# Scale and shift of the later modulations computed by GpSimd, and 52 more zero products on TensorE

## The chip, the cores and the metric

The kernel runs on the 8 cores of one Trainium2 chip. Each core takes one of the 8 batch elements; the cores do not exchange data. The metric is the device time in microseconds (us) of the slowest core. In this document PE is TensorE, DVE is VectorE, ACT is ScalarE, POOL is GpSimd and SP is SyncE, whose queue issues all transfers.

## The reference, cut to what matters

Four transformer layers follow each other on `x` (256 tokens by 256 features). Each has self attention, cross attention to a context of 77 rows, and a feed-forward part. Ahead of each of them the token vectors are normalised and then modulated by a scale and a shift that depend on the condition vector of the batch element:

```python
def _adaln(x, c, lw, lb, gw, gb, bw, bb):                 # layer 0
    g = (c @ gw + gb)[:, None, :]
    bt = (c @ bw + bb)[:, None, :]
    return _ln(x, lw, lb) * (1.0 + g) + bt
def _ada_ln(x, t, W, b):                                   # layer 1, three times
    scale, shift = jnp.split(t @ W + b, 2, axis=-1)
    return xn * (1.0 + scale) + shift
# layers 2 and 3, six parts of one product, for the three norms of the layer
mod = jax.nn.silu(time_emb) @ Wmod + bmod
sh1, sc1, sh2, sc2, sh3, sc3 = jnp.split(mod, 6, axis=-1)
h = _ln(x, ln1_w, ln1_b) * (1 + sc1[:, None, :]) + sh1[:, None, :]
```

Layers 0 and 3 have a weight and a bias of the norm beside the modulation, layers 1 and 2 have none. The kernel folds both into one `gain` and one `shift` per feature: gain = (1 + scale) * w, shift = (1 + scale) * b + moved; without w and b they are 1 + scale and moved.

## The kernel before, in words

**Stages.** The 12 sublayers are stages with the letters a to l: a, b, c are self attention, cross attention and feed-forward of layer 0, and so on. Tokens are handled in two tiles of 128 (tok 0 and 1). Every fp32 value that feeds a product is split in a high and a low fp16 part, and a product is three matmuls (L584 to L586): high*high, high*low, low*high. ACT makes the high parts, DVE or POOL the low ones by a subtraction.

**Order.** Each engine runs a list written out by hand: `PE_TEXT`, `ACT_TEXT`, `DVE_TEXT`, `POOL_TEXT`. A name like `Ta204` on PE is operation T (the turning, i.e. transposition, of probabilities), stage a, number 2, token tile 0, and the result goes to PSUM bank 4. S are scores, W the weighing of values, R the turning of heads, O the output projection, H the turning of the normalised tokens; q, k, v, K, V, f, g, u are projections; x, y, z rotations. On DVE, M takes maxima, T, R, H, v and so on make low parts or sums, and `m1.2` reduces chunk 2 of the modulation of layer 1. Engines wait on semaphores only, so what stands behind a waiting operation in its list waits too.

**Zero products.** `Z606` in `PE_TEXT` means six matmuls of a 128x512 tile of zeros into bank 6 (`keep_clock`, L664). Their result is never used. For banks 0 to 5 they first wait until the bank's last user has been read; for banks 6 and 7 (outputs) until the last sum has been copied.

**Weights.** SP brings 70 chunks of 128x1024 fp32 through five slots of `staging`, in the order of `plan_chunks`. A weight chunk is cast by ACT (L933) and its low part made by POOL (L1545, `c10` in `POOL_TEXT` is chunk 10); POOL then frees the slot. A modulation chunk is multiplied by the condition on POOL (L1555, `m1.2`), and DVE sums it (`reduce_mod`, L1393) and frees the slot.

**Gain and shift.** Behind the last reduction of a modulation DVE calls `gains` (L1398 to L1417): bias added (L1401), then gain and shift in two or three more small operations (L1410 to L1417), on tiles of 2 to 12 columns. It is called five times: for layer 0 norm 1 near 13 us, for layer 0 norm 2 (`m0.1`, at 42 us), layer 1 (`m1.2`, 99 us), layer 2 (`m2.2`, 176 us) and layer 3 (`m3.2`, 263 us). Their readers are `hidden_of` on DVE (L1199) and `high_hidden` on ACT (L952), which wait on `mod_ready` as `mods_needed` says. The value of 42 us is first read in stage c (from about 120 us), the others in stages d, g and j. POOL also raises the variance to the power -1/2 ahead of every stage (`P`, L1567), makes the low part of the turned queries (`X`, L1576), and takes one step of the context's norm (`x3`, L1605).

Of the kernel before, what the change touches and what calls it, by code (L numbers as in the profile page):

```python
# [100 lines left out]
Z606 qa000 ka001 ka012 xa003 ya004 qa105 ya010 ka101 xa102 ka113 qa015 Sa0041 ya100 ya112 qa113 va011 Sa2045 xa113  # L101
Z602 va111 xa014 va000 Ta003 Ta102 Ta204 Z601 va100 Ta305 Sa4032 Wa004 Z603 Ra000 Ta404 Wa103 Sa0151 Oa00 Ra100
Ta503 Sa6024 Oa10 Ta010 Ta115 Nb001 Wa203 Sa2115 Ra202 Ta603 Wa010 Ta704 Oa20 Ta212 Sa4110 Ta315 Z704 Ra014 Z703
Sa6102 Wa301 Kb103 Ta415 Ta514 Ra301 Oa01 Wa110 Ta614 Oa30 Ta712 Wa211 Ra110 Kb005 Ra211 Vb104 Wa312 Oa11 Hb0050
zb103 Ra312 Z601 Oa21 zb001 Oa31 qb004 qb102 Vb000 xb005 Hb0131 Z601 xb104 Z606 Sb002 Sb105 Z603 qb010 qb114 Sb301
# [10 lines left out]
Of01 Of11 Of21 Of00 Of31 Of10 Of20 Of30 Z001 Hg0104 Z213 Hg0021 kg015 qg010 vg014 kg001 vg002 qg005 Z604 Sg0101
Sg4124 Z613 Tg013 Tg115 Sg2110 Tg412 Z601 Tg513 Sg6145 Wg010 Tg212 Tg311 Sg2003 Wg214 Tg611 Tg715 Sg0040 Wg112 Tg201
Tg303 Wg315 Tg004 Sg6025 Rg013 Wg101 Tg100 Sg4042 Og01 Tg601 Tg703 Wg005 Tg404 Z601 Tg500 Z601 Hh0152 Z605 Wg201
Wg304 qh010 Rg003 Z602 Sh0125 Sh2114 Og00 Z701 Th010 Z705 Th113 Th212 Hh0015 Th314 Z702 Wh113 Wh212 Wh314 qh001
Wh015 Z703 Rh010 Z701 Sh2042 Sh0035 Z704 Oh01 Th201 Th300 Kk004 Th002 Vk003 Wh201 Wh300 Th105 Z601 Wh001 Hi0120  # L120
Wh105 Z604 Rh003 fi015 Oh00 fi111 Z705 Hi0002 Oi01 Oi11 Oi21 fi003 Oi31 fi105 Z602 Oi00 Hj0110 Oi10 Z202 Oi20 Oi30
kj012 vj013 qj015 Z704 Hj0001 Z709 kj002 qj005 vj003 Z603 Sj2101 Sj4025 Z610 Tj214 Tj313 Sj0001 Z603 Tj404 Tj505
Sj4123 Wj110 Tj004 Tj101 Sj2002 Wj205 Tj411 Tj513 Sj6052 Wj004 Tj201 Tj300 Z601 Sj6145 Wj213 Tj601 Tj702 Sj0135
Wj100 Tj612 Tj714 Wj301 Tj013 Rj000 Tj111 Z604 Oj00 Wj015 Wj312 Z703 Rj013 Hk0001 Z704 Oj01 qk004 Z604 Sk2052 Sk0030
Hk0114 Z604 Tk205 Z603 qk011 Wk204 Tk305 Tk002 Z601 Sk0143 Wk301 Z601 Tk105 Wk000 Sk2121 Tk014 Z601 Wk100 Tk115
# [52 lines left out]
c6 Xa00 c7 c8 Xa10 m0.1 c10 c11 c12 c13 Xa11 x3 Xa01 c14 c15 c16 c17 m1.0 c18 c19 c20 Pb00 c21 m1.1 c25 c26 Pb01 c27  # L178
Xb00 m1.2 Xb10 c28 Xb01 Xb11 c29 c30 c31 Pc00 c32 c33 c34 c35 Pc01 c36 c37 c38 Pd00 c39 c40 Pd01 c41 c42 c43 c44
m2.0 c45 c46 m2.1 c50 m2.2 c51 c52 c53 c54 Pe00 m3.0 Pe01 Pf01 Pf00 c55 c56 c57 Pg01 m3.1 Pg00 c58 m3.2 c62 Ph01  # L180
Ph00 c63 c64 c65 Pi01 Pi00 Pj01 c66 c67 Pj00 c68 c69 Pk00 Pk01 Pl00 Pl01
# [141 lines left out]
def build(nc, A, out, vec_at):  # L323
    with ExitStack() as ctx:
# [826 lines left out]
        def _(dve):  # L1151
# [246 lines left out]
            def gains(layer, group, n_groups):  # L1398

                cuts = slice(4 * group, 4 * group + 4 * n_groups)  # L1400
                nc.vector.tensor_tensor(mod_sum[:, layer, cuts], mod_raw[:, layer, cuts], col(f"mod_b{layer}", 4 * group,  # L1401
                                        4 * n_groups), ALU.add).then_inc(mod_step, 1)
                dve.wait_ge(mod_step, 2 * GAINS.index((layer, group)) + 1)
                m = mod_sum[:, layer, cuts].rearrange("p (n two d) -> p n two d", two=2, d=DT)
                scale, moved = (m[:, :, 0], m[:, :, 1]) if layer < 2 else (m[:, :, 1], m[:, :, 0])
                g, s = gain[:, layer, group:group + n_groups], shift[:, layer, group:group + n_groups]
                if f"ln_w{layer}" in V:
                    w, b = [col(f"ln_{x}{layer}", 2 * group, 2 * n_groups).rearrange("p (n d) -> p n d", d=DT)
                            for x in "wb"]
                    nc.vector.scalar_tensor_tensor(g, scale, 1.0, w, ALU.add, ALU.mult)  # L1410
                    t = mod_tmp[:, layer, group:group + n_groups]
                    nc.vector.scalar_tensor_tensor(t, scale, 1.0, b, ALU.add, ALU.mult).then_inc(mod_step, 1)
                    dve.wait_ge(mod_step, 2 * GAINS.index((layer, group)) + 2)
                    nc.vector.tensor_tensor(s, t, moved, ALU.add).then_inc(mod_ready, 1)
                else:
                    nc.vector.tensor_scalar(g, scale, 1.0, None, ALU.add).then_inc(mod_step, 1)
                    nc.vector.tensor_copy(s, moved).then_inc(mod_ready, 1)  # L1417
# [318 lines left out]
```

## Time and profile before

| what | value |
|---|---|
| median of 3 runs | 412.85 us (411.52 to 418.11) |
| the profiled execution's own time | 411.26 us |
| its span on the slowest core (core 4) | 409.3 us |
| spans of the 8 cores | 405.6 to 409.3 us |
| PE busy, share of the span | 362.5 us, 89% |
| DVE busy | 317.4 us, 78% |
| ACT busy | 294.4 us, 72% |
| POOL busy | 170.4 us, 42% |
| zero products (L664) | 218 matmuls, 62.6 us of busy time |
| mean granted clock of TensorE, core 4 | 0.978 |

The span runs from the first to the last instruction of the slowest core; the time of the execution is 1.96 us more. Busy time of PE counts each matmul from its start to its modelled end, and consecutive matmuls overlap, so that the sum of their durations is more than the time they hold the engine. The distance between the starts of two matmuls tells what one costs. An idle time in brackets behind a row is the time that the engine stood before it, and what ended the wait.

### The profile page before, as it was taken

What the parts mean: (1) busy time and instruction counts of PE and PEld (TensorE: products, weight loads), DVE (VectorE), ACT (ScalarE), POOL (GpSimd) and SP (SyncE); (2) the same over time, 40 slices, a digit from 0 to 9 for tenths busy, and PEclk for the clock granted to TensorE, in tenths of its full rate; (3) what the DMA queues carried; (4) which work ended last, traced back from release to release, by engine and by line L of the source; (5) the groups of instructions that cost most, each with busy time, mean ns of one, the idle gap of its engine ahead of it and who ended that gap; (6) DMA issues with size and microseconds to landing.
All of it is one profiled execution on the core that took longest, in us unless ns stands there. A gap on an engine that the chain in (4) does not pass through costs nothing.

```text
span 409.3 us, 11449 instructions; the slowest of 8 cores (405.6 to 409.3 us)
## 1 busy us (share of the span) xinstructions
PE 362.5 (89%) x4312; PEld 264.4 (65%) x4312; DVE 317.4 (78%) x758; ACT 294.4 (72%) x729; POOL 170.4 (42%) x116
## 2 busy tenths in 40 slices
PE   0999689999989899989998997998888988998997
PEld 0664366766768687668777885466666764665666
DVE  4779998999974668999688666999774558997952
ACT  1567499776997997986575583797793777966853
POOL 2499764797479589762000058200060260000000
PEclk9999899999998999999999998999996999999999
DMA  6984662442836646463000015620030000000000
GB/s 150 294 256 119 172 195 98 123 139 75 287 105 206 198 119 187 141 198 117 2 2 2 3 55 130 156 76 2 2 105 2 2 0 2 2 2 2 2 2 27
DMA packets 11781, 38.42 MB, mean 94 GB/s; under 512 B 1303, under 2 KB 2768, under 8 KB 11728
## 3 DMA queue, kind: packets, MB, share of 16 engines
q1 hardware_dynamic: 11728, 37.69, 30.8%
q8 instruction: 36, 0.59, 0.6%
q14 instruction: 17, 0.14, 0.1%
HBM read 37.42 MB, written 0.26 MB: 92 GB/s over the span
## 4 chain that ended last, share of the span: by engine, by line
PE 41%; DVE 23%; ACT 13%; POOL 9%; issue 6%; DMA 4%; SPq 2%; DVEq 0%; ACTq 0%; POOLq 0%
PE bank L584 9%; PE bank L586 7%; PE bank L585 7%; PE bank L664 5%; DVE turned L1158 5%; PE bank L817 5%; DVE neg_max L1350 5%; POOL ff_w L1545 4%; DMA staging<-in_w 4%; ACT probs L1065 4%; PE bank L786 2%; POOL self_w L1545 2%; PE bank L861 2%; ACT ff_w L933 1%; ACT L1115 1%
## 5 line engine op out<-in xcount | busy, mean ns | idle before, releaser
L1065 ACT ACTIVATE probs<-bank,neg_max 128x256 f32<-128x256 f32 (+1 forms) x256 | 83.3, 413 | 19.1 <-DVE neg_max L1350 18.3
L1567 POOL TENSOR_TENSOR rstd<-var_eps,minus_half 128x1 f32<-128x1 f32 x24 | 13.1, 549 | 150.6 <-DVE var_eps L1170 149.1
L1158 DVE TENSOR_TENSOR turned<-bank,turned 128x512 f16<-128x512 f32 (+1 forms) x96 | 63.8, 681 | 5.6 <-ACT turned L1076 5.1
L664 PE MATMUL bank<-zeros 128*128 128x512 f16 x218 | 62.6, 403 | 0.0
L1350 DVE TENSOR_REDUCE neg_max<-bank 128x2 f32<-128x512 f32 (+1 forms) x96 | 57.0, 612 | 5.7 <-PE bank L803 2.1
L817 PE MATMUL bank<-ident,probs 128*128 128x128 f32 (+1 forms) x384 | 56.3, 280 | 5.3 <-DVE ff_w L1256 3.5
L1076 ACT CAST turned<-bank 128x512 f16<-128x512 f32 (+1 forms) x96 | 54.5, 592 | 5.5 <-PE bank L817 5.0
L817 PEld LDWEIGHTS bank<-ident,probs 128*128 128x128 f32 (+1 forms) x384 | 42.5, 144 | 12.6 <-ACT probs L1065 5.4
L1545 POOL TENSOR_TENSOR cross_w<-staging,cross_w 128x1024 f16<-128x1024 f32 (+1 forms) x21 | 43.8, 2085 | 15.3 <-ACT cross_w L933 13.4
L1545 POOL TENSOR_TENSOR self_w<-staging,self_w 128x1024 f16<-128x1024 f32 x18 | 38.3, 2128 | 28.0 <-ACT self_w L933 27.6
L1545 POOL TENSOR_TENSOR ff_w<-staging,ff_w 128x1024 f16<-128x1024 f32 x18 | 38.3, 2130 | 15.6 <-ACT ff_w L933 14.4
L1158 DVE TENSOR_TENSOR tall<-bank,tall 128x256 f16<-128x256 f32 (+1 forms) x50 | 24.9, 503 | 12.6 <-ACT tall L1054 6.9
L664 PEld LDWEIGHTS bank<-zeros 128*128 128x128 f16 x218 | 21.3, 103 | 19.0 <-issue 8.2
L584 PE MATMUL bank<-hidden,ff_w 128*128 128x128 f16 x160 | 29.7, 229 | 0.0
L585 PE MATMUL bank<-hidden,ff_w 128*128 128x128 f16 x160 | 29.6, 229 | 0.0
L586 PE MATMUL bank<-hidden,ff_w 128*128 128x128 f16 x160 | 29.5, 228 | 0.0
L584 PE MATMUL bank<-hidden,self_w 128*128 128x128 f16 x160 | 27.7, 219 | 1.5 <-DVE hidden L1158 1.3
L584 PEld LDWEIGHTS bank<-values,turned 128*128 128x128 f16 x256 | 21.6, 96 | 9.9 <-issue 8.9
L933 ACT CAST self_w<-staging 128x1024 f16<-128x1024 f32 x20 | 20.9, 1047 | 9.6 <-DMA staging<-in_w 9.2
L585 PE MATMUL bank<-hidden,self_w 128*128 128x128 f16 x160 | 27.7, 219 | 0.0
L586 PE MATMUL bank<-hidden,self_w 128*128 128x128 f16 x160 | 27.7, 219 | 0.0
L1555 POOL TENSOR_TENSOR staging<-staging,cond 128x1024 f32<-128x1024 f32 x10 | 23.5, 2355 | 7.7 <-DMA staging<-in_mod_w 6.5
(203 smaller groups left out, 1118.7 us busy)
## 6 DMA issues: line engine op xcount, KB each, us to landing
staging<-in_w SPq DMA_DIRECT2D x58, 512.0 KB, 5.7
staging<-in_mod_w SPq DMA_DIRECT2D x11, 512.0 KB, 4.3
x<-in_x SPq DMA_DIRECT2D x1, 256.0 KB, 2.7
staging<-in_w SPq DMA_DIRECT2D x1, 256.0 KB, 4.3
out_dram<-x SPq DMA_DIRECT2D x2, 128.0 KB, 1.7
cond<-in_cond SPq DMA_DIRECT2D x1, 128.0 KB, 5.6
cos_t<-in_cos_t SPq DMA_DIRECT2D x1, 128.0 KB, 6.9
sin_t<-in_sin_t SPq DMA_DIRECT2D x1, 128.0 KB, 7.8
```

What stands on the lines that cost most here:

```text
L584: nc.tensor.matmul(o, left[HI], right[HI], start=start, stop=False)
L585: nc.tensor.matmul(o, left[HI], right[LO], start=False, stop=False)
L586: return nc.tensor.matmul(o, left[LO], right[HI], start=False, stop=stop)
L664: nc.tensor.matmul(banks[b][:], zeros[:, 0:P], zeros[:], start=True, stop=True)
L817: last = nc.tensor.transpose(bank(name)[0:n, i * P:(i + 1) * P], probs[:, ring, i * n:(i + 1) * n], ident[:])
L933: nc.scalar.copy(chunk_out(c, HI), staged(c)).then_inc(weights_high, 1)
L1065: last = nc.scalar.activation(probs[:, n % PROBS, r * w:(r + 1) * w], bank(name, k)[:, r * w:(r + 1) * w], ACT.Exp, bias=neg_max[:, n % 4, ...
L1076: nc.scalar.copy(turned[0:n, UNITS[name] % TURNED, HI], bank(name)[0:n]).then_inc(turned_high, 1)
L1158: return nc.vector.tensor_tensor(o, src, high, ALU.subtract)
L1350: nc.vector.tensor_reduce(neg_max[:, n % 4, 0:st.per], s, AXX, ALU.max, negate=True).then_inc(max_made, 1)
L1545: nc.gpsimd.tensor_tensor(chunk_out(c, LO), staged(c), chunk_out(c, HI), ALU.subtract)\
L1555: nc.gpsimd.tensor_tensor(s, s, cond[:, 0 if c[1] < 2 else 1].unsqueeze(1).to_broadcast([P, 4, D]), ALU.mult).then_inc(mod_multiplied, 1)
```

## The change

The four later calls of `gains` leave `DVE_TEXT`'s loop (the reductions stay) and are made by POOL, at four new names `g1` to `g4` in `POOL_TEXT`: `g1` between `c13` and `Xa11`, `g2` between `Xb10` and `c28`, `g3` between `c51` and `c52`, `g4` between `c62` and `Ph01`. The first call stays on DVE as `first_gains`, with the same operations. In `PE_TEXT` 12 new Z items are inserted ahead of an operation and 6 that stood there get a larger count, together 52 matmuls more (210 in the list before, 262 after, beside the 8 of the start).

```diff
 PE_TEXT, new or larger, with the name behind each (the rest of the list is the same):
+Z601 ka001   +Z613 Ta204   +Z703 Wa203   +Z601 xb005   +Z601 Wb304   +Z002 Wb310
+Z101 Hc0015  +Z203 kd102   +Z704 Rd201   +Z601 qe100   +Z601 Sg6145  +Z601 Sj4123
-Z001 Hg0104  +Z010 Hg0104    -Z601 Wh001   +Z606 Wh001
-Z704 Hj0001  +Z707 Hj0001    -Z603 Sj2101  +Z604 Sj2101
-Z703 Rj013   +Z704 Rj013     -Z604 Sk2052  +Z605 Sk2052
...
 POOL_TEXT:
-... c13 Xa11 ...      +... c13 g1 Xa11 ...
-... Xb10 c28 ...      +... Xb10 g2 c28 ...
-... c51 c52 ...       +... c51 g3 c52 ...
-... c62 Ph01 ...      +... c62 g4 Ph01 ...
...
 on DVE:
                     reduce_mod(c)
-                    if c == ("mod", 0, 1):
-                        gains(0, 1, 1)
-                    elif c[2] == 2:
-                        gains(c[1], 0, 3)
                     continue
...
 on POOL:
+            def gains(layer, group, n_groups):
+
+                at = GAINS.index((layer, group))
+                pool.wait_ge(mod_reduced, 1 + MOD_CHUNKS.index(("mod", layer, 1 if layer == 0 else 2)))
+                cuts = slice(4 * group, 4 * group + 4 * n_groups)
+                steps = 5 * (at - 1)
+                nc.gpsimd.tensor_tensor(mod_sum[:, layer, cuts], mod_raw[:, layer, cuts], col(f"mod_b{layer}", 4 * group,
+                                        4 * n_groups), ALU.add).then_inc(gain_step, 1)
+                pool.wait_ge(gain_step, steps + 1)
...
+                nc.gpsimd.tensor_scalar(g, scale, 1.0, None, ALU.add).then_inc(gain_step, 1)
+                pool.wait_ge(gain_step, steps + 2)
+                if f"ln_w{layer}" in V:
...
+                    nc.gpsimd.tensor_tensor(t, g, b, ALU.mult).then_inc(gain_step, 1)
+                    pool.wait_ge(gain_step, steps + 3)
+                    nc.gpsimd.tensor_tensor(g, g, w, ALU.mult).then_inc(gain_step, 1)
+                    nc.gpsimd.tensor_tensor(s, t, moved, ALU.add).then_inc(gain_step, 1)
+                else:
+                    nc.gpsimd.tensor_scalar(s, moved, 0.0, None, ALU.add).then_inc(gain_step, 3)
+                pool.wait_ge(gain_step, steps + 5)
+                pool.sem_inc(mod_ready, 1)
```

## Rows read from the trace of the kernel before

**Rows 1.** The page: busy us, share of the span and instructions of each engine.
```profile
PE 362.5 (89%) x4312; PEld 264.4 (65%) x4312; DVE 317.4 (78%) x758; ACT 294.4 (72%) x729; POOL 170.4 (42%) x116
```

**Rows 2.** All cores: span, mean granted TensorE clock.
```profile
core 4: 409.3 us, clock 0.978
...
core 6: 405.6 us, clock 0.992
```

**Rows 3.** Timeline of DVE: start, duration, line, operation, tiles, idle before.
```profile
42.15 1.97 DVE L1401 TENSOR_TENSOR mod_sum<-mod_raw,vec 128x4 f32<-128x4 f32 x1
...
44.42 2.00 DVE L1414 TENSOR_TENSOR shift<-mod_tmp,mod_sum 128x2 f32<-128x2 f32 x1
46.34 0.68 DVE L1256 TENSOR_TENSOR ff_w<-bank,ff_w 128x512 f32<-128x512 f32 x1
...
49.39 0.30 DVE L1448 TENSOR_TENSOR ctx<-key_tile,ctx 96x154 f16<-96x154 f32 x1
```

**Rows 4.** Timeline of POOL, at 42 to 47 us and at 175 us.
```profile
41.97 2.13 POOL L1545 TENSOR_TENSOR cross_w<-staging,cross_w 128x1024 f16<-128x1024 f32 x1 [0.18 <-POOL cross_w L1545]
44.28 2.12 POOL L1545 TENSOR_TENSOR cross_w<-staging,cross_w 128x1024 f16<-128x1024 f32 x1 [0.18 <-POOL cross_w L1545]
46.58 1.16 POOL L1576 TENSOR_TENSOR queries<-ff_w,queries 128x512 f16<-128x512 f32 x1 [0.18 <-POOL cross_w L1545]
...
175.30 2.14 POOL L1545 TENSOR_TENSOR cross_w<-staging,cross_w 128x1024 f16<-128x1024 f32 x1 [0.18 <-POOL self_w L1545]
```

**Rows 5.** Timeline of TensorE, 42 to 56 us.
```profile
42.67 1.04 PE L817 MATMUL bank<-ident,probs 128*128 128x128 f32 x8
47.16 1.09 PE L817 MATMUL bank<-ident,probs 128*128 128x128 f32 x4 [3.45 <-DVE ff_w L1256]
...
51.22 0.83 PE L803 MATMUL bank<-keys,queries 64*128 64x256 f16 x12
...
55.50 0.83 PE L803 MATMUL bank<-keys,queries 64*128 64x256 f16 x12 [0.20 <-DVE values L1158]
```

**Rows 6.** Stretches of core 4: us, busy of PE, PEld, DVE, ACT, POOL, clock, DMA.
```profile
43.51:46.92 3.41, 0.20 (x2) 0.00 (x0) 3.34 (x5) 0.44 (x1) 3.05 (x3) 1.00 0.70 157
46.92:50.34 3.42, 3.18 (x10) 1.72 (x11) 3.35 (x10) 2.32 (x5) 1.60 (x3) 0.50 0.97 298
...
248.30:251.70 3.40, 3.40 (x10) 1.21 (x9) 2.97 (x8) 1.12 (x4) 3.40 (x3) 0.50 0.50 152
...
309.70:313.20 3.50, 2.71 (x23) 2.44 (x23) 1.63 (x8) 0.79 (x4) 0.00 (x0) 0.51 0.00 0
```

**Rows 7.** Timeline of TensorE, rows from six later places.
```profile
61.52 0.19 PE L584 MATMUL bank<-values,turned 128*128 128x65 f16 x1 [0.92 <-DVE turned L1158]
...
178.42 0.41 PE L861 MATMUL bank<-ident,heads 128*128 128x128 f32 x2 [1.33 <-DVE heads L1373]
...
180.54 0.20 PE L584 MATMUL bank<-ctx,cross_w 96*128 96x77 f16 x1
...
247.78 0.44 PE L672 MATMUL bank<-ident,xn 128*128 128x128 f32 x2 [2.33 <-DVE xn L1176]
...
307.54 0.17 PE L584 MATMUL bank<-values_c,turned 77*128 77x17 f16 x1 [1.53 <-issue]
...
340.33 2.33 PE L664 MATMUL bank<-zeros 128*128 128x512 f16 x10
```

**Rows 8.** Timeline of DVE at the modulations of layers 2 and 3.
```profile
176.02 1.44 DVE L1401 TENSOR_TENSOR mod_sum<-mod_raw,vec 128x12 f32<-128x12 f32 x1
...
177.64 0.17 DVE L1363 RECIPROCAL recips<-bank 128x4 f32<-128x4 f32 x1
...
262.64 0.17 DVE L1401 TENSOR_TENSOR mod_sum<-mod_raw,vec 128x12 f32<-128x12 f32 x1
```

**Rows 9.** Small operations of POOL: group, count, busy us, mean ns, idle before.
```profile
L1567 POOL TENSOR_TENSOR rstd<-var_eps,minus_half 128x1 f32<-128x1 f32 x24 | 13.1, 549 | 150.6 <-DVE var_eps L1170 149.1 <-POOL ff_w L1545 0.5 <-POOL cross_w L1545 0.5
...
L1595 POOL TENSOR_TENSOR bias<-bias 12x256 f16<-12x256 f32 x1 | 0.7, 662 | 0.2 <-POOL self_w L1545 0.2
```

More of the change, by code:

```diff
@@ L100 @@
 PE_TEXT = """
[L101 to L105, printed above, removed]
@@ L116 @@
[L116 to L120, printed above, removed]
@@ L121 @@
[L121 to L125, printed above, removed]
@@ L126 @@
-Rk003 Tk210 Wk012 Z601 Wk114 Ok00 Tk315 Wk213 Z705 Wk312 Z701 Hl0041 Rk010 Z604 Ok01 fl005 fl103 Hl0120 Z610 Ol00
-fl011 Ol10 fl114 Ol20 Ol01 Ol30 Ol11 Ol21 Ol31
+Z606 qa000 Z601 ka001 ka012 xa003 ya004 qa105 ya010 ka101 xa102 ka113 qa015 Sa0041 ya100 ya112 qa113 va011 Sa2045
+xa113 Z602 va111 xa014 va000 Ta003 Ta102 Z613 Ta204 Z601 va100 Ta305 Sa4032 Wa004 Z603 Ra000 Ta404 Wa103 Sa0151 Oa00
+Ra100 Ta503 Sa6024 Oa10 Ta010 Ta115 Nb001 Z703 Wa203 Sa2115 Ra202 Ta603 Wa010 Ta704 Oa20 Ta212 Sa4110 Ta315 Z704
@@ L128 @@
+Tj201 Tj300 Z601 Sj6145 Wj213 Tj601 Tj702 Sj0135 Wj100 Tj612 Tj714 Wj301 Tj013 Rj000 Tj111 Z604 Oj00 Wj015 Wj312
+Z704 Rj013 Hk0001 Z704 Oj01 qk004 Z605 Sk2052 Sk0030 Hk0114 Z604 Tk205 Z603 qk011 Wk204 Tk305 Tk002 Z601 Sk0143
+Wk301 Z601 Tk105 Wk000 Sk2121 Tk014 Z601 Wk100 Tk115 Rk003 Tk210 Wk012 Z601 Wk114 Ok00 Tk315 Wk213 Z705 Wk312 Z701
+Hl0041 Rk010 Z604 Ok01 fl005 fl103 Hl0120 Z610 Ol00 fl011 Ol10 fl114 Ol20 Ol01 Ol30 Ol11 Ol21 Ol31
 """
@@ L177 @@
 POOL_TEXT = """
[L178 to L181, printed above, removed]
+c6 Xa00 c7 c8 Xa10 m0.1 c10 c11 c12 c13 g1 Xa11 x3 Xa01 c14 c15 c16 c17 m1.0 c18 c19 c20 Pb00 c21 m1.1 c25 c26 Pb01
+c27 Xb00 m1.2 Xb10 g2 c28 Xb01 Xb11 c29 c30 c31 Pc00 c32 c33 c34 c35 Pc01 c36 c37 c38 Pd00 c39 c40 Pd01 c41 c42 c43
+c44 m2.0 c45 c46 m2.1 c50 m2.2 c51 g3 c52 c53 c54 Pe00 m3.0 Pe01 Pf01 Pf00 c55 c56 c57 Pg01 m3.1 Pg00 c58 m3.2 c62
+g4 Ph01 Ph00 c63 c64 c65 Pi01 Pi00 Pj01 c66 c67 Pj00 c68 c69 Pk00 Pk01 Pl00 Pl01
 """
@@ L419, in build @@
         keys_placed, keys_added = sem("keys_placed"), sem("keys_added")
+        gain_step = sem("gain_step")
         max_made, masks_made = sem("max_made"), sem("masks_made")
@@ L1396, in reduce_mod, with first_gains @@
                 dve.sem_inc(slot_free[slot_of(c)], 1)
[L1398 to L1417, printed above, removed]
+            def first_gains():
+                nc.vector.tensor_tensor(mod_sum[:, 0, 0:4], mod_raw[:, 0, 0:4], col("mod_b0", 0, 4), ALU.add).then_inc(mod_step, 1)
+                dve.wait_ge(mod_step, 1)
+                scale, moved = mod_sum[:, 0, 0:2], mod_sum[:, 0, 2:4]
+                nc.vector.scalar_tensor_tensor(gain[:, 0, 0], scale, 1.0, col("ln_w0", 0, 2), ALU.add, ALU.mult)
+                nc.vector.scalar_tensor_tensor(mod_tmp[:, 0, 0], scale, 1.0, col("ln_b0", 0, 2), ALU.add, ALU.mult)\
+                    .then_inc(mod_step, 1)
+                dve.wait_ge(mod_step, 2)
+                nc.vector.tensor_tensor(shift[:, 0, 0], mod_tmp[:, 0, 0], moved, ALU.add).then_inc(mod_ready, 1)
             def low_weights(c):
@@ L1468, in _ @@
             dve.wait_ge(vectors_in, 16)
-            gains(0, 0, 1)
+            first_gains()
             for step in (hidden_of, low_hidden):
@@ L1577, in low_turned_queries @@
                     .then_inc(queries_turned, 1)
+            def gains(layer, group, n_groups):
[6 more added lines that the diff above has]
+                pool.wait_ge(gain_step, steps + 1)
+                m = mod_sum[:, layer, cuts].rearrange("p (n two d) -> p n two d", two=2, d=DT)
+                scale, moved = (m[:, :, 0], m[:, :, 1]) if layer < 2 else (m[:, :, 1], m[:, :, 0])
+                g, s = gain[:, layer, group:group + n_groups], shift[:, layer, group:group + n_groups]
+                nc.gpsimd.tensor_scalar(g, scale, 1.0, None, ALU.add).then_inc(gain_step, 1)
+                pool.wait_ge(gain_step, steps + 2)
+                if f"ln_w{layer}" in V:
+                    w, b = [col(f"ln_{x}{layer}", 2 * group, 2 * n_groups).rearrange("p (n d) -> p n d", d=DT)
+                            for x in "wb"]
+                    t = mod_tmp[:, layer, group:group + n_groups]
+                    nc.gpsimd.tensor_tensor(t, g, b, ALU.mult).then_inc(gain_step, 1)
[6 more added lines that the diff above has]
+                pool.sem_inc(mod_ready, 1)
             nc.gpsimd.memset(minus_half[:], -0.5).then_inc(exponent_set, 1)
@@ L1601, in _ @@
                     multiply_mod(("mod", int(name[1]), int(name[3])))
+                    continue
+                if name[0] == "g":
+                    layer, group = GAINS[int(name[1])]
+                    gains(layer, group, 1 if layer == 0 else 3)
                     continue
```

30 lines of the change are left out of this document (20 added, 10 removed).

## The prediction

> **What bounds the kernel now.** I read the page first. TensorE is busy 89% of the span [rows 1], but 218 of its matmuls are zero products that fill waits, so that share is not yet a bound. The list of cores comes next: core 4 is the slowest with 409.3 us at a mean clock of 0.978, core 6 needs 405.6 us at 0.992 [rows 2]. Then I followed the chain of waits through the places that the change touches, and read the timelines there.
>
> At 42 us the chain runs on DVE, through two additions on tiles of 4 and 2 columns that last 1.97 and 2.00 us [rows 3]. The same operation on 12 columns takes 0.17 us when GpSimd stands idle [rows 8]. What differs is the neighbour: GpSimd runs a subtraction from 41.97 to 44.10 and another from 44.28 to 46.40 [rows 4], and the two additions end at 44.12 and 46.42. Both read two tiles from SBUF; the operations between them, on one tile and a column, are not held. So DVE is held for the rest of GpSimd's operation, twice. The Trainium skill states this (SBUF — State Buffer, "SBUF: two separate sides"): the two engines share a port pair, whoever comes first holds it for the whole instruction, and the other is blocked. The trace agrees, with 1.97 and 2.00 us.
>
> Behind it TensorE waits 3.45 us for DVE's next result and starts again at 47.16 [rows 5]. In that stretch it is busy 0.20 of 3.41 us, and in the next its clock is at 0.50, the 1.2 GHz level [rows 6]. The same picture, a wait and then a clock of 0.5, stands at 248 and at 310 us [rows 6, 7].
>
> **Part 1, the stall at 42 us.** Without the four operations DVE goes on with L1256 at 42.15 instead of 46.34: 4.19 us less on DVE [rows 3]. TensorE is free from 42.67 + 1.04 = 43.71 [rows 5]. But the change puts 13 zero products exactly there. Ten take 2.33 us [rows 7], the last running on under its successor, so one costs 0.22 and 13 cost 2.86. TensorE reaches Ta204 at 46.57. Then come a turning of four (half of the 1.04 for eight: 0.52), a zero (0.22), va100 (six matmuls of the same 512 columns: 1.32) and a turning (0.52): the scores Sa40 start at 49.15 where they started at 51.22 [rows 5]. That is 2.1 us earlier, not 4.2. The ends: 4.2 if these zeros cost nothing later because DVE's backlog is the longer path; and -0.5 if the clock falls to the low level all the same, since then the 2.6 us from Ta204 to Sa40 take 5.2. I take 2.1, because the zeros keep TensorE at work in the very stretch that was empty before the clock fell [rows 6].
>
> DVE itself meets a new hold. L1448 also reads two tiles from SBUF; it ran at 49.39 beside an idle GpSimd [rows 3], and now comes at about 45.2, while GpSimd's subtraction lasts to 46.40 [rows 4]: 0.3 becomes up to 1.2 us. It costs nothing as long as the zeros hold TensorE, since the next part DVE needs from Ta204 is not there before 47.7 (Ta204's end at 47.1, and a cast); without that cover it is 0.9 us.
>
> **Part 2, the operations on GpSimd.** A tensor_tensor of 256 columns takes 0.66 us [rows 9], one of 1024 takes 2.13 [rows 4], so 1.91 ns a column and 0.17 us for none. I take 0.2 for each and 0.18 for each wait on its own semaphore [rows 4]: g1 is 5 x 0.38 = 1.9 us. The upper end is the power on one column, 0.55 [rows 9]: 3.65 us. A section of the Trainium skill speaks against such a move (GPSIMD Engine Reference, "3.1 Elementwise — side-by-side cycle accounting"): GpSimd's tensor_tensor is 1.96 times slower than DVE's. By that each would be 0.33 and g1 2.55 us, which no row here shows for so few columns.
>
> Queued behind g1 are Xa11 (from 46.58 to 48.5), the step x3, Xa01 and the chunks from c14. Xa01 then ends at 48.5 + 1.16 + 0.55 + 1.16 = 51.4, and its reader on TensorE, the scores Sa01, which began 4.3 us behind Sa40 [rows 5], comes at about 53.4: 2 us of cover, all but used up at the upper end (53.1). c14 starts about 51.4, behind ACT's cast as before. So nothing. g3 is the tighter one. It waits for DVE's reduction (until 175.9) and takes 3 x 0.38, so that c52, begun at 175.30 before [rows 4], begins at 177.1 and is done at 179.2. Its first reader is the context's projection Ch00, at 180.54 before [rows 7] and at about 179.9 after part 3: 0.7 us of cover. At 0.55 an operation it would be 0.4 us late; I take nothing. g2 and g4 fall in idle times of GpSimd. The gains are read more than 10 us later in every case.
>
> **Part 3, the other three places on DVE.** For layer 2, 176.02 to 177.64 goes away, 1.62 us, most of it one addition of 1.44 that ends with GpSimd's operation begun at 175.30 [rows 4, 8]. TensorE waited 1.33 us there, until 178.42 [rows 7]; four new zeros take 0.88 of it, so it starts at 177.97, 0.45 earlier, while DVE is 1.6 ahead. I take 0.8 of 0.45 to 1.6. For layer 3 it is four operations of 0.17 us, not held by GpSimd [rows 8], about 0.6 with their waits, for layer 1 three, 0.4; both engines are near the path there, so I take 0.4 of 0 to 1.0.
>
> **Part 4, the other zeros and the clock.** Besides Z613 and Z704 there are 35 new zeros, 7.7 us of TensorE. In the profile each group stands ahead of a wait, and is shorter than that: 9 more (1.98 us) ahead of 2.33, 5 more (1.1) ahead of 1.53 [rows 7]; the smaller ones, of 1 to 3 (0.22 to 0.66 us), stand before waits of which the one of 0.92 [rows 7] is typical for three, but for one in the first stage. The four for banks 0 to 3 wait for a bank for which the operation behind them waits anyway. So no cost by themselves. What they change is the clock. Core 4 is at the low level for 2 x 0.022 x 409.3 = 18.0 us, core 6 for 6.5: 11.5 us more for 3.7 us of span [rows 2], or 0.32 us for each. One stretch is in part 1. One each at 122 and 248 us (3.4 us long) and 6.8 us from 309.7 [rows 6] remain: 13.6 x 0.32 = 4.4 us if all go, 0 if none. At 248 the filling is nearly complete, at 122 and 308 it is partial; I take 2.6.
>
> **The sum.** 2.1 + 0.8 + 0.4 + 2.6 = 5.9 us off the profiled execution's 411.26: 405.4. The median of the runs, 412.85, stands 1.6 above that execution, another run at 411.52 only 0.3; I add 0.6: **406.0 us**, 1.7% less.
>
> **Rivals.**
> *The zeros are free and the clock stays up.* DVE's backlog behind 42 us is the path, so parts 1 to 3 give 4.2 + 1.6 + 1.0 and part 4 gives 4.4: 11.2 off, 400.7 with the 0.6. For it: the chain is on DVE from 30 to 47 us. Against it: TensorE's next turning stands behind the 13 zeros in its own queue.
> *The clock falls elsewhere.* The low stretches come back at other waits, once everything is 2 us earlier; then parts 1 and 3 leave 0.5 to 3: 409 to 411.5. For it: cores with the same program differ in how many such stretches they have [rows 2].
> *GpSimd becomes the late one.* At 3.65 us for g1, or more, Xa01, c14 and c52 come late and their readers on TensorE wait: 1 to 3 us back, 407 to 409.
> *Slower: the zeros lie on the path.* They are sized to waits of this profile, two of which the change itself removes. If the others shrink too, the 35 zeros cost up to 7.7 us with nothing back from the clock; with part 1 at -0.5 that is 411.3 + 0.6 + 8.2 = 420 at worst, 416 if half of it holds. From 27 of the 35 on (27 x 0.22 = 5.9) it eats the whole forecast.
> That the stall stays is no rival of its own: the held operations are gone, and L1448 is the only one that moves into their place.
>
> **Chances.** Forecast (403.5 to 408.5) 0.57, free zeros 0.15, clock elsewhere 0.17, GpSimd late 0.07, slower 0.04. The range 401.8 to 410.2 us leaves out the tail of the second case, the upper part of the third and the last. A measurement of this kernel tells about 2% from no change, 8.3 us, so faster means under 404.6: the second case and a sixth of the first, 0.25. Slower by over 2%: 0.02. Within 2%: 0.73.
>
> **What would show it.** Part 1: L1256 on DVE starts within 0.3 us of the reduction's end, 13 zeros stand ahead of Ta204, Sa40 starts near 49.2, and TensorE has no low clock at 47 us. Part 2: g1's five operations take about 1.9 us, and no wait on Xa01 follows. Part 3: the wait at 178.42 is gone. Part 4: no low clock at 248, and spans of the cores closer together. Wrong would be: Sa40 at 47 or at 51, new low stretches, or waits of TensorE that vanish while its zeros remain.

## The result and the profile after

The changed kernel takes 407.25 us (median of 10 runs, 405.21 to 410.40); the kernel before, in the same session, 412.69 (10 runs, 410.57 to 418.74). The ratio is 0.990, with the interval 0.987 to 0.992: 1.0% faster, within 2%. The forecast was 406.0 in a range of 401.8 to 410.2, so the time lies 1.25 us above it and inside the range, and the gain is smaller than the 1.7% foretold.

The page of the changed kernel, slowest core: busy us, share of the span, instructions; then the granted clock in 40 equal slices of the span, in tenths (9 is 90% or more).

```profile
PE 366.3 (91%) x4364; PEld 264.7 (65%) x4364; DVE 312.5 (77%) x744; ACT 294.0 (73%) x729; POOL 173.8 (43%) x132
...
PEclk9999999999999999999999999999999999999999
```

Against [rows 1] DVE lost 14 instructions and 4.9 us, GpSimd gained 16 and 3.4 us, TensorE gained 52 matmuls. Before, four slices were below 9, those from 41, 123, 246 and 307 us (8, 8, 8 and 6). None is left. The cores, us and clock:

```profile
core 0: 404.4 us, clock 1.000
...
core 4: 400.9 us, clock 1.000
...
core 6: 404.3 us, clock 1.000
```

Core 4, the slowest before [rows 2], is now the fastest of the eight, and core 0 the slowest. At an equal clock (0.999 to 1.000) the cores still differ by 3.5 us: something other than the clock sets the slowest of the eight now.

**The stall at 42 us.** DVE of core 0, in the same place as [rows 3]. Columns of a timeline: start us, us, engine, line, operation, output and inputs, partitions x elements, count, and in brackets the idle time before it and what ended it.

```profile
40.36 1.21 DVE L1394 TENSOR_REDUCE mod_raw<-staging 128x4 f32<-128x1024 f32 x1
41.71 0.69 DVE L1257 TENSOR_TENSOR ff_w<-bank,ff_w 128x512 f32<-128x512 f32 x1
...
44.93 1.23 DVE L1439 TENSOR_TENSOR ctx<-key_tile,ctx 96x154 f16<-96x154 f32 x1
46.08 0.68 DVE L1159 TENSOR_TENSOR turned<-bank,turned 128x512 f16<-128x512 f32 x1
```

The product L1257 follows the reduction by 0.14 us. L1439 (L1448 before), 0.30 us in [rows 3], is now held to 1.23: it ends at 46.16, just behind GpSimd's operation (45.99). TensorE and GpSimd of the same core:

```profile
42.24 1.04 PE L818 MATMUL bank<-ident,probs 128*128 128x128 f32 x8
43.11 2.97 PE L665 MATMUL bank<-zeros 128*128 128x512 f16 x13
45.92 0.60 PE L818 MATMUL bank<-ident,probs 128*128 128x128 f32 x4
...
48.40 0.83 PE L804 MATMUL bank<-keys,queries 64*128 64x256 f16 x12
...
43.86 2.13 POOL L1532 TENSOR_TENSOR cross_w<-staging,cross_w 128x1024 f16<-128x1024 f32 x1 [0.18 <-POOL cross_w L1532]
46.16 0.20 POOL L1572 TENSOR_TENSOR mod_sum<-mod_raw,vec 128x4 f32<-128x4 f32 x1 [0.18 <-POOL cross_w L1532]
46.45 0.23 POOL L1578 TENSOR_SCALAR gain<-mod_sum 128x2 f32<-128x2 f32 x1
46.76 0.20 POOL L1584 TENSOR_TENSOR mod_tmp<-gain,vec 128x2 f32<-128x2 f32 x1
47.04 0.20 POOL L1586 TENSOR_TENSOR gain<-gain,vec 128x2 f32<-128x2 f32 x1
47.19 0.19 POOL L1587 TENSOR_TENSOR shift<-mod_tmp,mod_sum 128x2 f32<-128x2 f32 x1
47.57 1.16 POOL L1563 TENSOR_TENSOR queries<-ff_w,queries 128x512 f16<-128x512 f32 x1 [0.18 <-POOL shift L1587]
```

The turning of eight (the row at 42.24) runs 0.43 us earlier than in [rows 5]; counted from it, the scores start 6.16 us behind instead of 8.55. On GpSimd the five small operations take 47.57 - 46.16 = 1.4 us, up to the start of the next one in its list. The stretch that was empty is now full, and at the high level (us, busy of PE, PEld, DVE, ACT, POOL, clock, DMA):

```profile
42.40:45.80 3.40, 3.40 (x22) 1.98 (x20) 3.28 (x8) 2.29 (x5) 3.22 (x2) 1.00 0.78 199
45.80:49.20 3.40, 3.40 (x31) 2.10 (x29) 2.17 (x4) 2.23 (x4) 2.79 (x8) 1.00 0.96 229
```

**The later places.** GpSimd of core 0 at layer 2, then TensorE's waits where [rows 7] had 1.33, 2.33 and 1.53 us:

```profile
174.88 0.21 POOL L1572 TENSOR_TENSOR mod_sum<-mod_raw,vec 128x12 f32<-128x12 f32 x1 [0.83 <-DVE mod_raw L1394]
175.18 0.24 POOL L1578 TENSOR_SCALAR gain<-mod_sum 128x6 f32<-128x6 f32 x1
175.58 0.23 POOL L1589 TENSOR_SCALAR shift<-mod_sum 128x6 f32<-128x6 f32 x1 [0.16 <-POOL gain L1578]
...
176.72 0.38 PE L862 MATMUL bank<-ident,heads 128*128 128x128 f32 x2
...
245.64 0.44 PE L673 MATMUL bank<-ident,xn 128*128 128x128 f32 x2 [0.40 <-DVE xn L1177]
...
304.43 0.17 PE L585 MATMUL bank<-values_c,turned 77*128 77x17 f16 x1 [0.45 <-issue]
```

The first wait is gone, the other two have shrunk by what the new zeros fill (1.98 and 1.1 us by the forecast's count).

**Where the time went.** TensorE turns normalised rows (`bank<-ident,xn`) at fixed places of its list, so their starts can be laid beside each other, counted from the first one behind the stall. Each number is a start in TensorE's timeline minus the start of the DVE reduction ahead of the stall on the same core (40.79, 39.24, 40.88, 40.36):

| kernel, core | 1st | 2nd | 4th | 6th | 7th | 11th | 12th | 15th | 16th | last |
|---|---|---|---|---|---|---|---|---|---|---|
| before, core 4 | 42.3 | 51.2 | 91.2 | 108.2 | 152.9 | 207.0 | 211.8 | 267.1 | 277.7 | 354.4 |
| changed, core 4 | 39.7 | 48.7 | 88.2 | 105.2 | 148.8 | 202.9 | 206.6 | 262.0 | 270.5 | 347.7 |
| before, core 0 | 42.5 | 51.7 | 91.2 | 108.2 | 153.1 | 207.2 | 210.9 | 266.4 | 275.3 | 352.1 |
| changed, core 0 | 39.9 | 50.8 | 90.3 | 107.3 | 151.2 | 205.3 | 209.0 | 264.4 | 272.9 | 350.0 |

Core 4 gained 2.6 us at the stall, 0.5 between the 2nd and 4th (low clock at 122 us), 1.1 between the 6th and 7th (the stall at 176 us), 1.1 from 11th to 12th (low clock at 248) and 2.1 from 15th to 16th (low clock at 310), and lost 0.4 behind the 16th and 0.1 ahead of the 15th; 6.7 in all, as far as rounded entries add up. Its span fell by 8.4 (409.3 to 400.9). The table leaves out the 1.55 us by which its reduction starts earlier (39.24 for 40.79); that reduction starts between 39.2 and 41.4 us on the eight cores of the changed kernel, and between 39.5 and 40.9 before, so this part is not credited to the change. Core 0 gained as much at the first place (2.6) and 1.0 at 176 us, but nothing from 11th to 12th and only 0.4 from 15th to 16th, where it had had 3.7 and 8.9 us against core 4's 4.8 and 10.6. And it gave 1.7 back between the 1st and 2nd, where the distance grew from 9.2 to 10.9. That is 2.1 in all. Between slowest core and slowest core, 354.4 and 350.0, 4.4 are left. In the experiments I use the median core and the slowest core of a run, each as a median over the runs: 407.0 and 410 us before, 403.0 and 405.5 changed. In some runs the cores of a die take a slower state, at a lower clock, and such runs are left out here and in the ratios.

What core 0 lost between the 1st and 2nd is read in the chain of waits of the changed kernel (start us, us, what), core 0 and then core 4, at the transfer of chunk 25:

```profile
77.08 4.48 DMA staging<-in_w
```
```profile
75.79 3.67 DMA staging<-in_w
```

and in the timelines of the two cores, in the same order, at ScalarE's casts of that chunk and of the next one, and at TensorE's next long wait:

```profile
81.65 1.04 ACT L934 CAST self_w<-staging 128x1024 f16<-128x1024 f32 x1 [1.65 <-DMA staging<-in_w]
...
85.91 1.04 ACT L934 CAST self_w<-staging 128x1024 f16<-128x1024 f32 x1 [1.22 <-PE bank L587]
...
90.20 1.12 PE L746 MATMUL bank<-by_sin,rot_m 128*128 128x512 f32 x2 [1.53 <-DVE by_sin L1244]
```
```profile
79.56 1.04 ACT L934 CAST self_w<-staging 128x1024 f16<-128x1024 f32 x1 [0.85 <-DMA staging<-in_w]
...
82.63 1.04 ACT L934 CAST self_w<-staging 128x1024 f16<-128x1024 f32 x1
...
87.00 1.13 PE L746 MATMUL bank<-by_sin,rot_m 128*128 128x512 f32 x2 [0.40 <-DVE by_sin L1244]
```

The weights of chunk 25 took 4.48 us to land on core 0 and 3.67 on core 4, and ScalarE stood 1.65 us where it stood 0.85. That is 0.8 of the 1.9 us by which the two cores now differ here (10.9 and 9.0). The rest comes with chunk 26. On core 0 it was issued at 79.9 us and landed 5.9 us later; ScalarE's cast of it, at 85.91, stood 1.22 us, where core 4's stood none. The row names a product of TensorE that ended at the same moment; the same cast on core 0 of the kernel without Z613 (below) stood 1.25 us and names the transfer. Behind it DVE's products are late, and TensorE waits 1.53 instead of 0.40. That the two transfers are the cause is read from these rows; the last two experiments tried chunk 25 alone. And they are not all of the spread: core 6, as late as core 0 with 404.3 us, has the good distance of 9.0 here, but its reduction ahead of the stall starts only at 41.36, 2.1 us behind core 4's.

### The profile page after: what moved, and what is told of

Its sections match the earlier page's. It is cut to its first block, busy times and chain, and to the rows that moved or that the text cites. A ratio compares the mean times of both kernels' runs of the same rounds, so it can differ in the third digit from the quotient of the medians.

```text
span 404.4 us, 11561 instructions; the slowest of 8 cores (400.9 to 404.4 us)
## 1 busy us (share of the span) xinstructions
PE 366.3 (91%) x4364; PEld 264.7 (65%) x4364; DVE 312.5 (77%) x744; ACT 294.0 (73%) x729; POOL 173.8 (43%) x132
## 4 chain that ended last, share of the span: by engine, by line
PE 42%; DVE 19%; ACT 13%; POOL 12%; issue 7%; DMA 4%; SPq 2%; ACTq 0%; DVEq 0%; POOLq 0%
PE bank L585 9%; PE bank L587 7%; PE bank L586 7%; PE bank L818 5%; DVE turned L1159 5%; PE bank L665 5%; DMA staging<-in_w 4%; POOL ff_w L1532 4%; DVE neg_max L1351 4%; ACT probs L1066 4%; POOL self_w L1532 3%; POOL cross_w L1532 2%; PE bank L787 2%; PE bank L862 2%; PE bank L804 2%
## 5 line engine op out<-in xcount | busy, mean ns | idle before, releaser
L665 PE MATMUL bank<-zeros 128*128 128x512 f16 x270 | 73.5, 389 | 0.0
L1532 POOL TENSOR_TENSOR cross_w<-staging,cross_w 128x1024 f16<-128x1024 f32 (+1 forms) x21 | 43.8, 2085 | 10.6 <-ACT cross_w L934 8.1
L818 PEld LDWEIGHTS bank<-ident,probs 128*128 128x128 f32 (+1 forms) x384 | 42.3, 143 | 8.9 <-ACT probs L1066 5.6
L665 PEld LDWEIGHTS bank<-zeros 128*128 128x128 f16 x270 | 25.9, 100 | 21.6 <-issue 5.6
L585 PE MATMUL bank<-hidden,ff_w 128*128 128x128 f16 x160 | 27.4, 219 | 0.0
L587 PE MATMUL bank<-hidden,ff_w 128*128 128x128 f16 x160 | 27.4, 219 | 0.0
L586 PE MATMUL bank<-hidden,ff_w 128*128 128x128 f16 x160 | 27.4, 219 | 0.0
```

What stands on the lines that cost most here:

```text
L585: nc.tensor.matmul(o, left[HI], right[HI], start=start, stop=False)
L586: nc.tensor.matmul(o, left[HI], right[LO], start=False, stop=False)
L587: return nc.tensor.matmul(o, left[LO], right[HI], start=False, stop=stop)
L665: nc.tensor.matmul(banks[b][:], zeros[:, 0:P], zeros[:], start=True, stop=True)
L818: last = nc.tensor.transpose(bank(name)[0:n, i * P:(i + 1) * P], probs[:, ring, i * n:(i + 1) * n], ident[:])
L1532: nc.gpsimd.tensor_tensor(chunk_out(c, LO), staged(c), chunk_out(c, HI), ALU.subtract)\
```

## The experiments

The theory: the two held additions cost nearly the whole 4.2 us, the 13 zeros take 1.5 to 2 of the gain back, and the other zeros earn 3 to 4 us by the clock. A first rival: the zeros are what keeps the clock up at 42 us, and without them the gain there is lost again. A second: not the neighbour on GpSimd but the place in DVE's list makes the additions long. A third question came with the last two runs: whether the late chunk costs what it does because of ScalarE's order.

**The changed kernel again**, no edit, beside the others.

> The changed kernel itself once more, as the measure for the three beside it. All theories: 0.985 to 0.994 of the kernel before; median span over the eight cores 402 to 403 us, the slowest core 1 to 4 us over it.

Measured: 407.81 us, ratio 0.989 (0.985 to 0.993), median core 403.0, slowest 406.0, mean clock 0.999. It repeats the result.

**The gains alone on GpSimd**, TensorE's list as before:

```diff
-... Ta102 Z613 Ta204 ...  (and 17 more places)
+... Ta102 Ta204 ...       (PE_TEXT of the kernel before)
```

> The gains on GpSimd, the order of TensorE as before (no new zeros). Theory A (the release of DVE is worth about 4 us at 42 us and 1.5 at 176 us; the new zeros give back part of it there and earn 3 to 4 us by the clock at 122, 248 and 310 us): scores Sa40 start 4 us or more earlier than before, not 2.4; the low clock stays at 248 and at 310 us on several cores; median span 402.5 to 404, so about as fast as the changed kernel. Rival B (the clock is all, DVE's release is hidden behind weights or ACT): 0 to 1.5 us faster than before. Rival C (the release is all, the zeros only cost): 1 us or more faster than the changed kernel.

Measured: 0.990 (0.985 to 0.994), median core 402.7, slowest 406.5, mean clock 0.989. The median core is as fast as with all zeros, although the clock is low in places. At 42 us it isn't low, even without one new zero: from 40 to 53.6 us it is 1.00 on all eight cores. Core 4, at 43 and at 307 us (columns of a stretch as above):

```profile
43.40:46.80 3.40, 2.93 (x19) 1.70 (x17) 3.28 (x8) 3.37 (x8) 3.04 (x3) 1.00 0.61 133
...
307.00:310.50 3.50, 2.79 (x24) 2.53 (x24) 1.54 (x8) 0.70 (x3) 0.00 (x0) 0.50 0.00 0
```

So the low stretch at 47 us went with the stall, and the first rival fell. The one at 310 us stayed, at 0.50 on this core, and is gone in the kernels where zeros fill the wait ahead of it. The first turning stands at 38.2 on core 3, 1.5 us ahead of the changed kernel's 39.7.

**The zeros alone**, the gains left on DVE:

```diff
-POOL_TEXT: ... c13 g1 Xa11 ...  (and g2, g3, g4)
+POOL_TEXT: ... c13 Xa11 ...     (PE_TEXT as changed)
```

> The 52 zeros, with the gains left on DVE. Theory A: the 13 zeros fall into the wait of 3.45 us and cost nothing, no core has a low clock at 47, 248 or 310 us, both held additions (2 x 2.0 us) are still there; 3 to 4.5 us faster than before in the median span, 403 to 404. Rival B: the same time as the changed kernel. Rival C: slower than before or equal.

Measured: 0.995 (0.992 to 0.999), median core 405.3, slowest 407.5, mean clock 0.999. TensorE of core 1 behind the thirteen zeros, and DVE:

```profile
43.54 2.97 PE L664 MATMUL bank<-zeros 128*128 128x512 f16 x13
47.16 0.63 PE L817 MATMUL bank<-ident,probs 128*128 128x128 f32 x4 [0.65 <-DVE ff_w L1256]
...
42.14 1.97 DVE L1401 TENSOR_TENSOR mod_sum<-mod_raw,vec 128x4 f32<-128x4 f32 x1
44.15 0.16 DVE L1410 SCALAR_TENSOR_TENSOR gain<-mod_sum,vec 128x2 f32<-128x2 f32 x1
```

The held addition is there again (1.97), the turning starts at 47.16 as in [rows 5], but at full clock: 0.63 us for four where [rows 5] shows 1.09. Here the zeros do keep the clock up (1.00 from 46.5 to 50 us on all eight cores), and the first turning stands at 41.1 instead of 42.3 on core 4. The median core's 1.7 us is what the zeros bring where the stall stays: the clock, less what they cost themselves. The expectation of 3 to 4.5 us missed. It took the low stretches of one core for those of all: the 11th and 12th turning stand 4.8 us apart on only four cores of the kernel before (2 to 5), and 3.7 on the other four. The two parts alone give 4.3 and 1.7, together only 4.0: they don't add up, and the next experiment shows why: Z613 has nothing left to protect once the stall is gone, and costs its time.

**The changed kernel without Z613:**

```diff
-Ta003 Ta102 Z613 Ta204 Z601 va100
+Ta003 Ta102 Ta204 Z601 va100
```

> The changed kernel without the 13 zeros ahead of Ta204. Theory A: TensorE turns Ta204 at about 43.6 instead of 46.3 and Sa40 starts 1.5 to 2.5 us earlier; the clock stays full at 47 us since the long wait is gone with the stall; the median span falls by 1.5 to 2 us against the changed kernel, to 400.5 to 401. Rival D (DVE is the longer path behind 42 us, or the weights of 77 to 86 us are): no change within 0.5 us. Rival E (those zeros hold the clock up): a low clock at 47 us comes back and it is 1 us slower.

Measured: 405.06 us, 0.983 (0.980 to 0.987), median core 401.2, slowest 403.2, clock 1.000. Its median core is 1.8 us faster than the changed kernel's, 1.5 faster than with the gains alone and 4.1 faster than with the zeros alone. The expectation was 400.5 to 401. TensorE and DVE of core 4:

```profile
40.84 1.47 PE L818 MATMUL bank<-ident,probs 128*128 128x128 f32 x12
...
45.50 0.83 PE L804 MATMUL bank<-keys,queries 64*128 64x256 f16 x12 [1.12 <-DVE turned L1159]
...
43.53 1.23 DVE L1439 TENSOR_TENSOR ctx<-key_tile,ctx 96x154 f16<-96x154 f32 x1
```

The turnings now run on without a gap (x12), and the next thing that TensorE waits for is DVE behind L1439: 1.12 us. The first turning stands at 37.9: 4.4 us less than before, close to the 4.19 that DVE was freed of, plus a clock that no longer falls.

**Seventeen zeros ahead of three waits** (at 122, 248 and 310 us), and no others (the 9 more at Z010, 5 more at Z606, Z002 and Z101, added to the list of before; gains on GpSimd):

```diff
-Wb310 Hc0015   -Z001 Hg0104   -Z601 Wh001
+Z002 Wb310 Z101 Hc0015   +Z010 Hg0104   +Z606 Wh001
```

> Gains on GpSimd, and of the 52 zeros only the 17 ahead of Wb310, Hc0015, Hg0104 and Wh001, the places before the low clock at 122, 248 and 310 us. Theory A: these make the clock full in nearly all cores, and without the 13 ahead of Ta204 the release at 42 us comes through whole: median span 401 to 401.5, as without Z613, or 0.3 less since Z704 is gone. Rival: the many single zeros are what holds the clock, then low stretches stay and the median span is 402 to 402.7, as with the gains alone.

Measured: 0.986 (0.983 to 0.990), median core 401.3, slowest 403.5, clock 0.999. As fast as the one before, within what is measured (0.983 and 0.986 overlap). The other 22 zeros that it lacks, Z704 among them, neither cost nor bring anything that shows. The worth of the clock, with the stall gone: 402.7 - 401.3 = 1.4 us.

**L1439 out of GpSimd's way.** `x1`, the statistics of the context, which ends in L1439, goes behind two turnings of DVE (from the kernel without Z613):

```diff
-m0.1 xa01 Ma30 va00 Ta00 x1 Ta10 Ta20 va10
+m0.1 xa01 Ma30 va00 Ta00 Ta10 Ta20 x1 va10
```

> The changed kernel without Z613, and with the context's statistics (x1) behind Ta20 on DVE instead of in front of Ta10. Theory A: the subtraction L1439, with two tiles from SBUF, held for 1.23 us beside GpSimd's subtraction of 1024 columns, now meets only its small operations and takes 0.3 to 0.5; TensorE's wait of 1.12 us ahead of Sa40 is gone and the median span falls by 0.7 to 1.1 us against the kernel without Z613, to 400.1 to 400.5. Rival: the hold is hidden there (ACT or the turning of Ta20 is late), no change.

Measured: 0.988 (0.983 to 0.992), median core 402.0, slowest 404.2: no gain, rather 0.8 us lost. Core 1, DVE and then TensorE, and ScalarE of core 7:

```profile
43.69 1.29 DVE L1159 TENSOR_TENSOR turned<-bank,turned 128x512 f16<-128x512 f32 x2 [0.42 <-ACT turned L1077]
...
45.55 0.31 DVE L1439 TENSOR_TENSOR ctx<-key_tile,ctx 96x154 f16<-96x154 f32 x1
...
44.64 0.83 PE L804 MATMUL bank<-keys,queries 64*128 64x256 f16 x12
...
47.66 0.44 PE L862 MATMUL bank<-ident,heads 128*128 128x128 f32 x2 [0.71 <-DVE heads L1374]
...
55.87 0.19 PE L585 MATMUL bank<-values,turned 128*128 128x65 f16 x1 [0.58 <-DVE turned L1159]
```
```profile
48.80 1.04 ACT L934 CAST cross_w<-staging 128x1024 f16<-128x1024 f32 x1 [2.12 <-DMA staging<-in_w]
```

The hold is gone (0.31) and the wait of 1.12 with it. DVE now waits 0.42 for ScalarE, and the small operations of `x1` stand ahead of the heads: TensorE waits 0.71 there. Still 0.6 of the held 0.9 us comes through: the heads start 8.38 us behind the reduction, where core 1 of the kernel without Z613 has 8.95. It does not last. At 55.87 TensorE waits 0.58 for another product of DVE, which is not there in the kernel without Z613, and the scores behind it start 17.85 us behind the reduction against 17.82. On three of the eight cores (0, 5, 7) ScalarE moreover stands 2.0 to 2.1 us ahead of a weight cast, as on core 7 above, where three cores of the kernel without Z613 stand 1.4 to 1.6. So the hold of L1439 is real and on the path for some 9 us, and a later wait for DVE swallows what its removal wins.

**The same without Z704:**

```diff
-Td014 Td110 Z704 Rd201
+Td014 Td110 Rd201
```

> The same, and without the four zeros ahead of Rd201. Theory A: they give back 0.2 to 0.3 us at 176 us, and the clock does not fall there: median span 0.2 to 0.3 us below the kernel before it. Rival: the clock falls behind 178 us on some cores, 0.5 us slower.

Measured: 0.989 (0.984 to 0.993), median core 401.6, slowest 404.2. 0.4 us for the median core, less than the intervals of the two ratios tell apart. In the turnings, 6th to 7th shrank from 43.6 to 43.4, as in the kernel with the gains alone. By that, four zeros of 0.22 us cost about a quarter of their time.

**The additions on DVE, but later** (from the kernel before): only the gains of layer 0's second group move, behind `Ta50`, where GpSimd stands idle.

```diff
-                    if c == ("mod", 0, 1):
-                        gains(0, 1, 1)
...
+                if name == "gain1":
+                    gains(0, 1, 1)
+                    continue
 DVE_TEXT:  -Ta50 Nb00   +Ta50 gain1 Nb00
```

> The kernel before, with the gains of layer 0 left on DVE but made behind Ta50 (about 57 us), where GpSimd waits. Theory A (it is the neighbour that holds, not the operation): both additions take about 0.17 us instead of 1.97 and 2.00, DVE is released at 42 us, and the median span falls by 3.5 to 4 us to 403 to 403.5, nearly as with all gains on GpSimd (402.7 without new zeros; the difference is the 1.4 us hold at 176 us, which stays). Rival F (DVE needs 2 us for such a small operation behind a reduction, or for a store so close to its semaphore): the two additions take 2 us there too and nothing is won.

Measured: 0.998 (0.992 to 1.003), median core 403.5, slowest 408.3, mean clock 0.990. DVE of core 4, and GpSimd beside it:

```profile
56.37 0.14 DVE L1401 TENSOR_TENSOR mod_sum<-mod_raw,vec 128x4 f32<-128x4 f32 x1
56.55 0.16 DVE L1410 SCALAR_TENSOR_TENSOR gain<-mod_sum,vec 128x2 f32<-128x2 f32 x1
56.63 0.15 DVE L1412 SCALAR_TENSOR_TENSOR mod_tmp<-mod_sum,vec 128x2 f32<-128x2 f32 x1
56.81 0.16 DVE L1414 TENSOR_TENSOR shift<-mod_tmp,mod_sum 128x2 f32<-128x2 f32 x1
...
57.50 2.13 POOL L1546 TENSOR_TENSOR cross_w<-staging,cross_w 128x1024 f16<-128x1024 f32 x1 [2.96 <-ACT cross_w L933]
```

Same instructions, same engine: 0.14 and 0.16 us in the middle of an idle GpSimd, where they took 1.97 and 2.00 beside a working one [rows 3]. This run moves the place in the list together with the neighbour. What tells them apart is [rows 8]: in layer 3 of the kernel before, the same addition stands right behind its reduction, as at 42 us, but beside an idle GpSimd, and takes 0.17. So the neighbour holds them, and the second rival fell. 3.5 of the 4.3 us that the move to GpSimd gives the median core come from leaving this one place; which engine does the work matters little. The ratio shows almost none of it, because its slowest cores stand 4.8 us above its median core. The profile has one such core, core 5 with 411.2 us. Its reduction ahead of the stall starts at 42.41 us, 1.8 to 3.4 us behind the others'. Between the 6th and 7th turning it takes 47.9 us, the others 44.7 to 45.0: the transfer issued at 160.11 took 5.8 us to land, where cores 1 to 4 and 6 show 3.7 to 3.9 for it, and ScalarE stood 2.18 us ahead of the cast behind it. Why such transfers come late stays open.

**The late chunk behind ScalarE's next operations.** In ScalarE's list, from the kernel without Z613 and from the one with seventeen zeros:

```diff
-Vb10 Aa00 c25 Ra31 Hb00 zb10
+Vb10 Aa00 Ra31 Hb00 c25 zb10
```

> The changed kernel without Z613, and ACT casts chunk 25 (weights of stage d) behind Ra31 and Hb00 instead of in front of them. In the changed kernel ACT waits there for the transfer, 0.85 us on core 4 and 1.65 on core 0, with Ra31 queued behind it, and core 0 ends 3.5 us later than core 4. Theory G (the late cores are late because a transfer that lands late holds ACT there): Ra31 no longer waits, the distance from the first to the second turning of stage b is 8 to 9 us on all cores instead of 9.0 to 10.9, the median span falls by 0.5 to 0.9 us, to 400.4, and the slowest core stands less than 2 us over the median. Rival H (the lateness comes from other places, or from what c25 itself releases): median span and slowest core unchanged within 0.4.

> The same move of chunk 25, with the gains on GpSimd and only the 17 zeros ahead of Wb310, Hc0015, Hg0104 and Wh001. Theory G: median span 400.4 to 400.8 (401.3 without the move), slowest core less than 2 us over it. Rival H: 401.3 and 2.2 us over it, as without the move.

Measured: median core 402.2, slowest 403.6, time 405.36 us for the first; 401.6, 403.8 and 405.67 for the second, from two runs. The ratios (0.969) are of no use, as the kernel before took 418.81 us beside these two, so I compare spans. Against their parents, 401.2 and 403.2, 401.3 and 403.5, nothing is won, and the first loses 1.0 us on its median core, which neither expectation had. From the 1st to the 2nd turning it now takes at least 9.3 us on every core, where the good cores of the parents have 9.0. The worst takes 10.4 (10.0 and 10.1 in the parents, 10.9 in the changed kernel). On that core, core 1 of the first, ScalarE no longer waits for chunk 25 but 1.15 us for chunk 26, which stayed in its place. So moving one cast is no cure, and no run moved both. What makes one core's transfer slower than another's wasn't found.

## Why the prediction was right or wrong

The time fell in the range, and the picture of the stall held. The size of the gain did not: 5.9 us were summed up and 4.0 to 4.5 came on the cores together, so that the time lies inside is owed in part to the width of the range. The steps share the miss unevenly. All numbers of after are from core 4, the core that the forecast was made on, unless said.

**Part 1** (2.1 us). 2.6 on core 4; from the turning of eight to the scores 2.4 on core 0. On core 0 the zeros start where the list of before showed TensorE idle, Ta204 stands 2.81 us behind their start (forecast 2.86), the scores at 48.40, that is 48.83 in the frame of before (49.15). The end value 4.2 was real as well: without Z613 the first turning comes 4.4 us earlier, so these zeros cost 1.8. The reason given for taking them as useful, that they keep TensorE at work ahead of the clock's fall, missed: with the gains alone the clock is at 1.00 there. They filled a wait that the same change removed. The forecast had this as the general danger of its slower rival ("sized to waits of this profile, two of which the change itself removes") and priced it only for the other 35.

**L1448** was forecast at up to 1.2 us and took 1.23. "Without that cover it is 0.9 us" held at first and missed in the end: with the zeros gone L1439 stands in the chain, and taking the hold away won 0.6 us there, of which nothing was left 9 us later.

**One sentence was wrong:** that the operations between the two held additions, L1410 and L1412, read one tile and a column and so are not held. The rows name two SBUF tensors for each (`mod_sum,vec`). In the kernel before they start at 44.15 and 44.23: GpSimd's gap lies there, between its operations of 41.97 to 44.10 and from 44.28 [rows 4]. They got through between two of GpSimd's operations, and no run here shows what they take beside one. The sum didn't rest on it.

**Part 2** (nothing). Right: g1 took 1.4 us (1.9 forecast), 0.19 to 0.23 for each operation, with waits of 0 to 0.1 between them instead of 0.18; no wait on Xa01 follows, and c14 starts at 50.32. The rule that spoke against the move (the Trainium skill, GPSIMD Engine Reference, "3.1 Elementwise — side-by-side cycle accounting") made it an estimated 0.33 for each. The trace doesn't agree for so few columns: 0.20 and 0.19 on GpSimd against 0.14 and 0.16 for the same two additions on DVE, 1.2 to 1.4 times as long.

**Part 3** (0.8 for layer 2, 0.4 for layers 1 and 3). Layer 2: 1.1 on core 4, 1.3 in the kernel with the gains alone (44.7 to 43.4). That is inside "0.45 to 1.6" and above the 0.8 that was taken: the four zeros didn't stand fully in the way, they cost about 0.25. Layers 1 and 3: 0.1 at most in the turnings; the term was too large by 0.3.

**Part 4** (2.6 from 0 to 4.4). All stretches went in the profiled execution (clock 0.999 to 1.000). On core 4 they gave 0.5 at 122 us, 1.1 at 248 and 2.1 at 310: 3.7, more than forecast. The step that failed is another one: the forecast took core 4's low stretches, the most of any core shown in [rows 2], for the kernel's. The kernel's time is that of whichever core is last. Of the kernel before's eight cores two have the low stretch at 122 us and four the one at 248; all have one near 310, core 4 the longest. Core 0, whose clock had fallen less, gained nothing at 248 and 0.4 at 310, and the median core 1.4 to 1.7 from the zeros that pay. Once core 4 had its 6.7 us, others were last: core 0 gave 1.7 back behind two late transfers. The sum (5.9) came out at 6.7 on core 4 (from the stall on), at 4.0 on the median core, 4.5 from slowest to slowest, and about 4.2 in the ratio of runs. The rival "the clock falls elsewhere" pointed at what differs between the cores, but at the wrong thing; none of the rivals had the transfers.

**The remainder.** From the 16th turning to the last, core 4 takes 0.4 us longer (77.2 against 76.8; rounded entries of the table make it 0.5), core 0 0.3 longer. DVE shows an idle time there in the changed kernel and with the gains alone, and none in the same place before or with the zeros alone. Core 0 of the changed kernel:

```profile
360.09 0.43 DVE L1187 TENSOR_TENSOR bank<-bank,x 128x256 f32<-128x256 f32 x1 [0.36 <-issue]
```

Nothing in the trace releases it ("issue"). It goes with the gains on GpSimd, not with the zeros, and its cause is open.

**The rivals.** Free zeros (400.7) would have needed Z613 to cost nothing; it cost 1.8, and without it the kernel gives 405.1, still not 400.7. GpSimd late: no. Zeros on the path: only the 13, for 1.8 us.

## What to carry to other kernels

When a change removes a wait, strike the filling that was sized to that wait in the same step: here the filler cost 1.8 of the 4.3 us that the move had won. A tiny operation that reads two SBUF tiles should be placed by what the other engine does at that moment, not by how long it takes alone. And a forecast for several cores needs the sum for the typical core beside that of the slowest: what only the slowest lacks is won until the next core is last, and no further.
